# A gated graph network and three graph attention layers: LayerNorm folded into the projections, value product in 32-column tiles

**Profile.** How to read it: one execution, slowest core, us unless ns; L and a number is a source line. 1 busy time by engine, 2 the same in 40 slices (tenths; PEclk the granted TensorE clock), 3 DMA queues, 4 the chain that set the end, 5 groups by cost and what they waited for, 6 DMA issues and landing times.

```text
span 434.8 us, 9150 instructions; the slowest of 8 cores (430.3 to 434.8 us)
## 1 busy us (share of the span) xinstructions
PE 420.3 (97%) x3412; PEld 397.4 (91%) x3412; DVE 281.0 (65%) x698; ACT 260.2 (60%) x664; POOL 183.0 (42%) x430
## 2 busy tenths in 40 slices
PE   7999999999999999999999999999999989999993
PEld 6999999999899999989999999999999979888783
DVE  4685343577665747667766557665448797578973
ACT  2455454336957565647776566455445996696772
POOL 4053323254133555633432644465333206235664
PEclk9999999999999999999999999999999998899997
DMA  7940000210000000210000000000000000000002
GB/s 214 230 175 2 2 0 2 62 60 2 2 2 0 2 2 0 86 57 8 26 1 2 2 2 2 0 26 2 26 1 2 2 0 2 2 2 0 3 24 74
DMA packets 7243, 12.00 MB, mean 28 GB/s; under 512 B 928, under 2 KB 2336, under 8 KB 7200
## 3 DMA queue, kind: packets, MB, share of 16 engines
q1 hardware_dynamic: 7200, 11.42, 8.7%
HBM read 9.32 MB, written 2.10 MB: 26 GB/s over the span
## 4 chain that ended last, share of the span: by engine, by line
PE 78%; ACT 7%; DVE 6%; POOL 4%; issue 2%; DMA 2%; SPq 0%; POOLq 0%; DVEq 0%; ACTq 0%
PE gates_rz L765 10%; PE gates_rz L767 9%; PE gates_rz L766 9%; PE gates_ih L765 5%; PE gates_ih L767 5%; PE gates_ih L766 5%; PE node_bank L834 4%; PE att_bank L783 4%; PE att_bank L977 4%; PE att_bank L988 2%; PE att_bank L765 2%; PE node_bank L886 2%; PE att_bank L970 2%; PE att_bank L767 2%; PE att_bank L766 2%; PE att_bank L917 2%
## 5 line engine op out<-in xcount | busy, mean ns | idle before, releaser
L695 POOL TENSOR_TENSOR dd<-h_feat,nn 128x256 f32<-128x256 f32 x48 | 36.0, 749 | 96.0 <-ACT nn L1035 94.3
L765 PE MATMUL gates_rz<-h_hi,whh_hi 128*128 128x256 f32 x192 | 57.1, 298 | 0.2 <-DVE whh_lo L1141 0.2
L765 PE MATMUL gates_rz<-u_hi,wc_hi 128*128 128x256 f32 x192 | 56.7, 295 | 0.4 <-DVE u_lo L1189 0.4
L767 PE MATMUL gates_rz<-u_hi,wc_lo 128*128 128x256 f32 x192 | 53.9, 281 | 0.0
L767 PE MATMUL gates_rz<-h_hi,whh_lo 128*128 128x256 f32 x192 | 53.9, 281 | 0.0
L766 PE MATMUL gates_rz<-u_lo,wc_hi 128*128 128x256 f32 x192 | 53.8, 280 | 0.0
L766 PE MATMUL gates_rz<-h_lo,whh_hi 128*128 128x256 f32 x192 | 53.8, 280 | 0.0
L1194 DVE SCALAR_TENSOR_TENSOR pre<-tr,hn 128x256 f32<-128x256 f32 x48 | 22.2, 463 | 48.0 <-ACT hn L1025 47.8
L1024 ACT ACTIVATE tr<-gates_rz,half_b 128x256 f32<-128x256 f32 x48 | 22.7, 472 | 48.7 <-PE gates_ih L767 47.8
L1063 ACT ACTIVATE prob<-prob,mtop 128x128 f32<-128x128 f32 x128 | 40.6, 396 | 12.9 <-DVE mtop L1264 12.7
L765 PEld LDWEIGHTS gates_rz<-u_hi,wc_hi 128*128 128x128 f32 x192 | 36.3, 189 | 0.7 <-DVE u_lo L1189 0.6
(11 more groups left out here) (234 smaller groups left out, 1317.3 us busy)
## 6 DMA issues: line engine op xcount, KB each, us to landing
h_feat<-in_xT SPq DMA_DIRECT2D x8, 256.0 KB, 4.4
x_in<-in_x SPq DMA_DIRECT2D x8, 256.0 KB, 5.6
out<-result SPq DMA_DIRECT2D x7, 256.0 KB, 2.0
adj_in<-in_adj SPq DMA_DIRECT2D x8, 128.0 KB, 5.8
prob<-in_p SPq DMA_DIRECT2D x3, 256.0 KB, 8.6
y<-in_wT SPq DMA_DIRECT2D x2, 256.0 KB, 5.9
xn<-in_wih SPq DMA_DIRECT2D x2, 256.0 KB, 4.7
y<-in_whh SPq DMA_DIRECT2D x2, 256.0 KB, 7.5
```

The lines of the kernel that those rows point to most:

```text
L695: pool.tensor_tensor(dd[c][:], h_feat[r][:, c, :], nn[c][:], ALU.subtract).then_inc(d_ready[c], 1)
L765: pe.matmul(o, w_hi, x_hi, start=start, stop=False, skip_group_check=True)
L767: return pe.matmul(o, w_lo, x_hi, start=False, stop=stop, skip_group_check=True)
```

**Old kernel.**

| | us |
|---|---|
| median of 3 executions | 436.93 (436.19 to 437.0) |
| the profiled execution's own time | 436.59 |
| its span on the slowest core (core 5) | 434.8 |
| TensorE busy in the span | 420.3 |
| VectorE | 281.0 |
| ScalarE | 260.2 |
| GpSimd | 183.0 |

**Task.**

```python
# x: (128 graphs, 128 nodes, 256), adj: (128, 128, 128), float32
for i in range(3):                                # layer 0, gated recurrent
    m = einsum('bnd,de->bne', h, weight[i])
    h = gru_cell(einsum('bst,bsd->btd', A, m), h, w_ih, w_hh, b_ih, b_hh)
x = layernorm(x + h)                              # (x - mean) / sqrt(var + eps)
# layer 1: 8 heads of 32 columns
h = (x @ proj_kernel + proj_bias).reshape(b, n, 8, 32)
logit = leaky_relu(lf[:, :, None, :] + ls[:, None, :, :], 0.2)   # lf, ls: h . attn_fst / attn_snd
attn = softmax(where(adj == 1, logit, -9e15), axis=2)
x = layernorm(x + einsum('bijh,bjhc->bihc', attn, h))
# layers 2 and 3: one head, h = x @ W; s1, s2 = h @ a1, h @ a2
# leaky_relu(s1 + s2, 0.2), mask, softmax (layer 2 over axis 1, layer 3 over axis 2)
x = layernorm(x + elu(att @ h))                   # layer 2
x = layernorm(x + att @ h)                        # layer 3
```

**Patch.**

- Layer 1's value product: the values of a head (32 columns) become the stationary operand and the probabilities the streamed one; the output is turned, 32 partitions for each head. A new step O holds it, VectorE copies it to SBUF, and step A turns it back with two transposes. The sum of each row's exponentials, until now a column of ones beside the values, is taken by ScalarE's accumulator.
- The row mean of each transposed weight panel is subtracted on chip and the panel turned by TensorE (a new kind of panel, "flip"), in place of a load of the untransposed weights. T reads unnormalised rows, and the drain of P multiplies by 1 / std.
- Scores: one Prelu on ScalarE out of PSUM, in place of a scaled copy on ScalarE and a minimum on VectorE.
- Fillers: bf16 identity after the first; planned by 56 ns in place of 213, and 0.9 of the idle time in place of 0.7.
- Priorities (LEAN, PAIR_LEAN) and the estimated durations are other numbers; the second graph's normalisation of layer 0 is a task of its own.

```diff
-FILL = 0.7
+FILL = 0.9
+SMALL_PRODUCT = 56
...
-LEAN = [[266837, 266837, 266837], [6451, 6451, 6451], ...
-PAIR_LEAN = [0, 0, 0, 0, 0, 0, 0, 0]
+LEAN = [[1849060, -783638, -6515738], [2535094, -2783905, -5768258], ...
+PAIR_LEAN = [-20024, 596435, -2109744, -2212246, -7189736, 2699971, -47706, -6363526]
...
+                elif what == "flip":
+                    pe.wait_ge(centred, m)
+                    for dc in range(KC):
+                        for kc in range(KC):
+                            last = pe.transpose(bank[:, dc * D + kc * P:dc * D + (kc + 1) * P], raw_pT[m][:, kc, dc * P:(dc + 1) * P], ident[:])
...
+                eye = ident_b if k else ident
                 for _ in range(n):
-                    pe.matmul(node_bank[:, 0:P], ident[:], ident[:], start=True, stop=True)
+                    pe.matmul(node_bank[:, 0:P], eye[:], eye[:], start=True, stop=True)
...
-                    pe.wait_ge(*applied(q, layer - 1))
-                    src = y0[s] if layer == 1 else xn[s]
+                    if layer == 1:
+                        pe.wait_ge(turn_drained, SLOT[p, LAYERS - 1] + 1)
+                    else:
+                        pe.wait_ge(*((added[s], nth(q, n - 1, graphs=1)) if layer == 2 else drained(q, at(q, 2, "A"))))
+                    src = y0[s] if layer == 1 else y[s]
...
-                if layer == 1:
+                if kind == "O":
...
                     for h in range(H):
-                        last = pe.matmul(bank[:, h * (C + 1):(h + 1) * (C + 1)], probT[s][:, h, :], h1[s][:, u, h, :], start=True, stop=True)
+                        c, row = divmod(h * C, P)
+                        last = pe.matmul(bank[row:row + C, c * P:(c + 1) * P], h1[s][:, u, h * C:(h + 1) * C], probT[s][:, h, :], start=True, stop=True)
+                    return last
+                if layer == 1:
+
+                    pe.wait_ge(*drained(q, at(q, 1, "O", u)))
+                    for c in range(KC):
+                        last = pe.transpose(bank[:, c * P:(c + 1) * P], below[s][:, u, c * P:(c + 1) * P], ident[:])
...
-                    act.activation(h2[s][:, u, :], bank[:, 0:L2C], ACT.Copy).then_inc(drained(q, j)[0], 1)
+                    w, count = norm(q, layer - 1)
+                    act.wait_ge(shift_ready[s][w], count)
+                    act.activation(h2[s][:, u, :], bank[:, 0:L2C], ACT.Copy, scale=rstd[s][w][:, u:u + 1]).then_inc(drained(q, j)[0], 1)
...
-                    act.activation(e, bank[:, 0:w * P], ACT.Copy, scale=-SLOPE).then_inc(scaled_ready[s], 1)
+                    act.activation(e, bank[:, 0:w * P], ACT.Prelu, alpha=SLOPE).then_inc(drained(q, j)[0], 1)
...
-                        last = act.activation(e, e, ACT.Exp, scale=-1.0, bias=mtop[s][u % 2][:, h:h + 1])
+                        last = act.activation(e, e, ACT.Exp, bias=mtop[s][u % 2][:, h:h + 1],
+                                              accum_out=zsum1[s][:, u // 2, HU * (u % 2) + h:HU * (u % 2) + h + 1])
...
+            def centre(m):
+
+                dve.wait_ge(weight_in[f"p{m}T"], 16)
+                mean = row_mean[:, m - 1, :]
+                settle(dve.tensor_reduce(mean, raw_pT[m], AX.X, ALU.add, negate=True))
+                settle(dve.tensor_scalar(mean, mean, 1.0 / D, None, ALU.mult))
+                for c in range(KC):
+                    last = dve.tensor_scalar(raw_pT[m][:, c, :], raw_pT[m][:, c, :], mean[:, c:c + 1], None, ALU.add)
+                last.then_inc(centred, 1)
...
-                    e = prob[s][u % 2][:, 0:w, :]
-                    b = bank[:, 0:w * P].rearrange("p (a b) -> p a b", a=w)
-                    dve.wait_ge(scaled_ready[s], nth(q, i, graphs=2, each=2))
-                    dve.scalar_tensor_tensor(e, b, -1.0, e, ALU.mult, ALU.min).then_inc(taken[0], 1)
-
                     dve.wait_ge(*taken)
-                    dve.tensor_reduce(mtop[s][u % 2][:, 0:w], e, AX.X, ALU.min).then_inc(mtop_ready[s], 1)
+                    dve.tensor_reduce(mtop[s][u % 2][:, 0:w], prob[s][u % 2][:, 0:w, :], AX.X, ALU.max, negate=True).then_inc(mtop_ready[s], 1)
...
+                if kind == "O":
+                    dve.wait_ge(att_filled[s], filled(q, j))
+                    dve.tensor_copy(below[s][:, u, :], bank[:, 0:D]).then_inc(taken[0], 1)
```

More of the change, by code:

```diff
@@ L69 @@
 POS = {n: {c: j for j, c in enumerate(CONTENT[n])} for n in CONTENT}
-PANELS = [("fold", (i, gate)) for i in range(LAYERS) for gate in range(GATES)] + [("terms", m) for m in ("p1", "bias", "p2", "p3")]
+PANELS = ([("fold", (i, gate)) for i in range(LAYERS) for gate in range(GATES)] + [("flip", m) for m in (1, 2, 3)]
+          + [("terms", m) for m in ("p1", "bias", "p2", "p3")])
 N_FOLDS = LAYERS * GATES
@@ L163, in tasks @@
     for m in (1, 2, 3):
[L164 to L165 removed]
+        task("dve", ("centre", m), 1400, loaded(f"p{m}T"), *([of("dve", "centre", m - 1, lag=0)] if m > 1 else []))
     for q, (what, m) in enumerate(PANELS):
@@ L170, in tasks @@
             task("pe", ("panel", q), 1728, *deps, loaded(f"wT_{m[0]}"), loaded(f"wih_{m[1]}"))
+        elif what == "flip":
+            task("pe", ("panel", q), 436, *deps, of("dve", "centre", m))
+        else:
+            task("pe", ("panel", q), 860, *deps, *([of("dve", "centre", int(m[1]))] if m != "bias" else []), of("dve", "heads"))
+            task("dve", ("panel", q), 700, of("pe", "panel", q), of("dve", "panel", q - 1, lag=0))
+        if what != "terms":
             task("act", ("panel", q), 478, of("pe", "panel", q))
             task("dve", ("panel", q), 602, of("act", "panel", q))
-        else:
-            task("pe", ("panel", q), 860, *deps, loaded({"p1": "p1T", "p2": "p2T", "p3": "p3T", "bias": "p1"}[m]), of("dve", "heads"))
-            task("dve", ("panel", q), 700, of("pe", "panel", q), of("dve", "panel", q - 1, lag=0))
     for p in range(PAIRS):
@@ L251, in tasks @@
         more = POOL_APPLY * (n - 1)
-        task("pool", ("norm0", q), 1350 + more, of("dve", "norm0", q))
-        task("act", ("apply0", q), 493, of("pool", "norm0", q, lag=LAT - more))
+        task("pool", ("norm0", q), 1350, of("dve", "norm0", q))
+        if n > 1:
+            task("pool", ("more0", q), more, of("pool", "norm0", q, lag=0), (("pe", ("att", q, POS[n][1, "T", 0], 0)), LAT))
+        first = ("pe", ("att", q, POS[n][1, "T", 0], 0))
+        task("act", ("apply0", q), 493, of("pool", "norm0", q), (first, LAT))
         drain = {}
@@ L276, in tasks @@
             else:
-                deps += [of("dve", "panel", len(PANELS) - 1)] + [of("dve", "weights", m) for m in (1, 2, 3)]
+                deps += [of("dve", "panel", len(PANELS) - 1)]
             if kind == "T":
-                deps += ([of("act", "apply0", q), of("pool", "norm0", q)] if layer == 1 else [att("act", A1, 1), att("pool", A1)] if layer == 2
-                         else [att("act", (2, "A", 0), 3), att("pool", (2, "A", 0), 2)])
+                deps += ([of("dve", "turn", SLOT[p, LAYERS - 1])] if layer == 1 else [att("dve", A1, lag=LAT - n * 408 - 40)] if layer == 2
+                         else [att("dve", (2, "A", 0), 2, lag=LAT - n * 408 - 60)])
             if kind == "P":
-                deps += [att("dve", (layer, "T", 0)), of("dve", "weights", layer)]
+                deps += [att("dve", (layer, "T", 0))]
             if kind == "R":
@@ L288, in tasks @@
                 deps += [att("act", (layer, "X", u), 1)]
-            if kind == "A" and layer != 2:
-                deps += [att("act", (layer, "Y", 2 * u + 1 if layer == 1 else 0))]
+            if kind == "O":
+                deps += [att("act", (layer, "Y", 2 * u + 1))]
+            if kind == "A" and layer == 1:
+                deps += [att("dve", (layer, "O", u))]
+            if kind == "A" and layer == 3:
+                deps += [att("act", (layer, "Y", 0))]
             if kind == "A" and layer == 2:
@@ L293, in tasks @@
             spent = {"T": cost(0, 218), "P": 748 if layer == 1 else 718, "R": cost(20, 56), "X": 690 if layer == 1 else cost(20, 168),
-                     "Y": 436 if layer == 1 else cost(0, 109), "A": 1792 if layer == 1 else cost(0, 432)}[kind]
+                     "Y": 436 if layer == 1 else cost(0, 109), "O": 660, "A": 218 if layer == 1 else cost(0, 432)}[kind]
             task("pe", part, spent, *deps)
@@ L300, in tasks @@
             elif kind == "P":
+                scaled = of("pool", "norm0", q) if layer == 1 else att("pool", A1, lag=LAT - more) if layer == 2 else att("pool", (2, "A", 0), 2, lag=LAT - more)
                 if layer == 1:
-                    task("dve", part, 420, me("pe"))
+                    task("dve", part, 450, me("pe"), scaled)
                 else:
-                    task("act", part, 266, me("pe"))
+                    task("act", part, 320, me("pe"), scaled)
                     drain[b] = me("act")
@@ L312, in tasks @@
                 task("act", part, 478, me("pe"))
-                task("dve", part, 1330, me("act"))
```

(66 more changed lines are left out.)

65 lines of the change are left out of this document (34 added, 31 removed).

**Outcome.** The kernel now needs 3.0% less time.

The changed kernel takes 423.45 us (median of 4, 422.95 to 424.08), against 436.87 us for the kernel before on the same chip: ratio 0.9701, 95% interval 0.9688 to 0.9713, so 13.4 us or 3% less. The eight cores span 419.2 to 421.8 us; before they spanned 430.3 to 434.8 us.

A forecast was written before the change was run, and what follows sets the result against it. TensorE was taken to bound the kernel until late, the other engines after 350 us. From 437 us: product 8 and 3, turn 3, order 4 saved, weight panels 1 added, giving 420 us, range 410 to 431.

The forecast's parts named there:

- The rival: Alternative tested by restoring the old value product: order of work and clock carried the gain, at most 428 us; no chance given.
- fewer stalls; 4 us: Whole kernel: the new order of work was to leave fewer stalls, saving 4 us, the least certain term.
- Product, 11 us after what ScalarE holds back: Layer 1's value product in four concurrent column tiles: 8 us saved in the dense stretch, 3 of 6 after 350 us.
- The way to end slower: Layer 1's column tiles don't overlap: all 16 graphs add 4 us, ScalarE's accumulator reads another 5, giving 445 us.
- Accumulator reads, 3 us held back: After 350 us, ScalarE's reads of exponential sums were to leave 3 us of the product's 6 us gain there.
- Turning before the norm, 3 us: Final chain: the turn no longer waits for normalised rows, about 1 us saved in each of three layers.

**Why the prediction was right, and where it missed.**

Forecast was 420 us (410 to 431); measured were 423.45 us, 13.4 us less than before where 17 were forecast. Direction and range held, and so did the largest term. The sum missed in the term for the order of work, and in adding up terms that depend on one another.

**Main cause.** Layer 1's value product, its heads in 32-column tiles that run side by side, takes 0.57 us a graph in place of 1.71, plus 0.22 us to turn the result back. With the old product put back into the changed kernel, every other instruction in its place and the clock at 1.00 in both, the kernel took 439.8 us: 16.3 us more. Less the turning, which that kernel kept (16 x 0.22 = 3.5 us), the product nets by estimate 12.8 us, beside the 13.4 gained in all. With the old priorities, and with the old product in an order planned for its length, it was 10 to 12 us, part of that the clock. The kernel with the old product and the tuned priorities was not tuned for that product, so 12.8 may be somewhat high.

**The rival.** It was that the new order and the clock carried the gain. Alone they don't: the new order at a clock of 1.00 with the old product is that same 439.8 us, slower than the kernel before (436.7). But the order is no side issue: with the old priorities the changed kernel took 432.15 us, 8.7 us more than with its own, and kept a third of the gain.

**The product needs company.** Added alone to the kernel before, in an order planned anew under the old priorities, it made that one 7.8 us slower (445.67 against 437.88 us; up to 2 us of it a lower clock on two cores early on). ScalarE was busy 10.00 and 9.97 us of 10 from 345 us, VectorE carried the chain of waits after that, and TensorE's fillers grew from 18.2 to 34.3 us. With the change's other operations added (the scores by one Prelu in place of two passes, the weights centred on chip, a split normalisation, the fillers, the planned durations), but still the old priorities and the turn waiting for the norm, the kernel took 437.51 us, some 8 us less. Without that wait it took 432.15 us, and with the tuned priorities 423.45. So what turned TensorE's saving into time was first these other operations and then the order. The fillers had no effect in two runs of their own; which of the rest gives the 8 us is open.

**The step that failed: "fewer stalls; 4 us" from the new order, added to the other terms.** Putting back the old priorities cost 8.7 us, twice the term. The stalls are fewer only against the same operations in the old order: 41.7 us of TensorE's idle and filler time against 51.8. Against the kernel before they are more, 41.7 us in place of 32.7, while TensorE's work without fillers fell from 402.1 to 380.1 us. The new order kept stalls from eating more of the other gains, so its 8.7 us can't be added to the product's 12.8: together they exceed the 13.4 measured.

**Product, 11 us after what ScalarE holds back: about right**, 12.8 measured. The tiled batch was put at 0.65 us; the next instruction started after 0.57, and the last record ended after 0.64. The Trainium skill, page TensorEngine Tiling (Array Packing), sections Theoretical Speedup and When to Use Tiling, gives up to four times for a dimension of 32 and names the swap of the two operands for it. Here the batch went from 1.71 to 0.57 us, 3.0 times, with the same operands swapped. The way to end slower, tiles that don't overlap, did not come; its own terms (437 + 4 + 5) give 446 us where 445 was written.

**Accumulator reads, 3 us held back: too much.** Without layer 1's sums the kernel took 422.53 us, 0.9 us less, although ScalarE was busy for 11 us less. In the changed order ScalarE's extra time runs beside TensorE.

**Turning before the norm, 3 us: the right size as far as it could be isolated.** Putting the wait back under the old priorities cost 3.5 to 5.4 us. Under the new ones, with the order planned anew, it cost 19.5 us, part of it a clock that fell to 0.50 after a pause of TensorE; most of the rest must be a plan that the priorities no longer suit, which is inferred from the difference of the two and not shown directly.

**Missing from the sum: the clock.** In the kernel before, the granted clock of five cores fell between 345 and 375 us, on the slowest to 0.54 between 365 and 370 us. The three that kept it there ended at 430.3 to 431.1 us, against 434.8 us for the slowest, so up to 4 us of the 13 us between the slowest cores of the two kernels went with the clock. The fillers, which seemed made for that, had no part: with the old ones back the kernel took 422.55 us at a clock of 1.00 from 345 to 410 us, and the new ones put into the kernel before gave 437.37 us, no change.

**Open.** Prelu for two passes and the centring of the weights were not run apart; together, with the split normalisation, fillers and planned durations, they gave 8 us under the old priorities. The product's net 12.8 us, the order's 8.7 and the wait's 3.5 to 5.4 overlap, and no run divides the 13.4 among them. The old operations under priorities tuned anew were not run either.

**What to carry to other kernels.**

Where one engine is full from end to end, price a shorter operation by the distance between its batches' starts, not by the length of one record (280 ns before and 278 after, while the batch fell from 1.71 to 0.57 us), and test it with every other instruction left in place. In a kernel with a planned static order, a shorter operation, the steps around it and a fit order are one change: alone the product lost 7.8 us, so a part that "does nothing" by itself may still be the main cause. Look at the side engines by stretch: in that kernel ScalarE was 100% full for 20 us where its average was 61%. How much one such stretch costs is not shown; the last pair left the gated stage at 371 us both in a kernel of 445.7 us and in one of 432.2.

**What the runs showed of the hardware.**

- Column tiles also shorten the weight load: 109 ns for 32 columns against 192 ns for 128, f32, and the matmuls of four tiles overlap, so that 16 records of some 275 ns span 0.64 us and the next instruction starts after 0.57.
- The granted clock fell while TensorE counted as busy. Between 345 and 375 us it was below 1.00 on five cores of the kernel before, on all eight of that kernel with the new fillers, and on all eight of the changed kernel with old priorities and old product between 360 and 380 us. It stayed at 1.00 there with the old product in the new order and with the new product in either order. In the kernel before it fell on the slowest core during the fifth batch of 33 streamed columns since 345 us, on core 0 already between 350 and 355 us (0.84), and on cores 0, 3 and 4 also between 125 and 135 us (0.74 to 0.92), another stretch with such batches. That these few columns are the cause is suggested by these runs, not shown. With the tiled product it fell in the run whose turn waits for the norm, after a pause: 1.62 us busy of 5, then 0.50.
- Reading the accumulator shows as a record of 192 to 197 ns on the mean after each exponential of 128 columns, but the pair follows at 385 ns a step (1.54 us for four) against 293 ns without (1.17 us for four): 92 ns more a step. Over 128 of them ScalarE was busy for 10.9 us more (272.4 against 261.5).
- Prelu ran among Tanh, Exp, Copy and Identity with a single table load in the whole trace, 1283 ns at the start. The Trainium skill, page ScalarE: Activation LUTs, section Table sets: the hidden batching unit, says that cheap functions stand in every set and that tanh and exp share one; the trace agrees for the latter, and for Prelu it shows no further load.
